# Expert tiles: 23 expert numbers read ahead of the first tile, and eight row buffers for six

## The chip, the cores and the metric

The kernel runs on one core of one Trainium2 chip. The time is the device time of one execution in microseconds (us). Before the change it is 282.64 us, the median of three runs (281.92 to 282.95).

## What is computed

The input `x` is 16 batches of 128 x 256 numbers. Each batch goes through a masked attention with 8 heads and a projection; the result is then treated as 2048 tokens of 256 values. A router picks one of 8 experts for every token, and the token passes through that expert alone (gate and up projection, silu, down projection), is weighted, and is added to `x`:

```python
x = x + ffn(cond(x, cond_2048, Wq, Wo), router_w, gate_w, up_w, down_w)
# inside ffn, one expert per token:
expert, weight = top_idx[:, 0], softmax(top_vals)[:, 0]
act = silu(x @ gate_w[expert].T) * (x @ up_w[expert].T)
out = weight * (act @ down_w[expert].T)
```

## The kernel before

The program has one hand-written instruction stream for each engine; the streams meet only at semaphores, and each engine takes its own instructions in order. The first part of the program, which the change does not touch, does attention for the 16 batches in a software pipeline of 20 steps and writes, for every token, one row of 521 numbers (hidden state, logits, weight, and the `x` to add) to `rows_dram`.

The second part sorts the tokens by expert. TensorE counts tokens (lines 588 to 590), VectorE turns the counts into a rank for every token and into a table that says which token stands in which place (lines 881 to 935). The places are cut into tiles of 128 rows, and a tile holds tokens of one expert only. With 2048 tokens and 8 experts, 23 tiles are always enough (`NS = 23`). Line 927 writes the expert's number of every tile to `expert_i`, a row of 23 integers in SBUF, and lines 932 and 935 write the lists of rows to fetch and to write back.

The third part is the loop over the 23 tiles. For tile n:

- GpSimd (POOL) fetches its 128 rows with an indirect DMA into the buffer `got[n % SRING]` (line 355). Its loop first issues `SRING` fetches; from then on it waits for the result of tile m (`y_done`, line 348), issues the write-back of tile m (line 351) and then the fetch of tile m + SRING into the buffer that has become free.
- TensorE transposes the rows (`turn_got`, line 615), ScalarE copies them (line 760), TensorE multiplies with the gate and up weights of the tile's expert (`gate_up`, line 624), ScalarE and VectorE make the activation (lines 766 and 944), TensorE transposes it (`turn_act`, lines 634 and 635), ScalarE copies it (lines 772 and 773), and TensorE multiplies with the down weights (`down`, lines 642 and 644). VectorE adds `x` and writes `y_sb[m % SRING]` (line 952).
- TensorE runs these four steps for four neighbouring tiles in one turn of its loop: `turn_got(n)`, `gate_up(n - 1)`, `turn_act(n - 2)`, `down(n - 3)`.

The weights of all experts lie in SBUF, and the number of the expert selects a slice of them. That number must be in a register of TensorE's sequencer, so `expert_of` (line 606) reads it from `expert_i` there: at the head of each turn of the loop once for `gate_up` and once for `down`, 46 reads in all. In the first turns there are none, one or one. `SRING = 6` stands at line 20.

Of the kernel before, what the change touches and what calls it, by code (L numbers as in the profile page):

```python
# [16 lines left out]
NEG = -1e30  # L17
NH = 8
DK = P // NH
SRING = 6  # L20

# [15 lines left out]
def adaln_ffn(nc, x, cond, wqT, wvT, woT, routerT, guT, dnT, out):  # L39
# [10 lines left out]
    NS = TOK // P + E - 1  # L50
# [10 lines left out]
    with ctx:  # L61
        def sb(name, shape, dt=F32):
            return ctx.enter_context(nc.sbuf_tensor(name, shape, dt))

        def sem(name):
            return ctx.enter_context(nc.semaphore(name))

        def sems(name, n):
            return [sem(f"{name}{i}") for i in range(n)]
# [79 lines left out]

        got = [sb(f"got{r}", [P, ROW]) for r in range(SRING)]  # L150
        gotT = sb("gotT", [P, 2, NT, P])
        silu = sb("silu", [P, 2, I])
        act_sb = sb("act_sb", [P, 2, I])
        actT = sb("actT", [P, 2, NT, P])
        y_sb = [sb(f"y_sb{r}", [P, T]) for r in range(SRING)]

# [65 lines left out]
        experts_found = sem("experts_found")  # L222
        got_in = sems("got_in", SRING)
        g_turned = sem("g_turned")
# [7 lines left out]
        y_done = sem("y_done")  # L232
        y_out = sems("y_out", SRING)

# [9 lines left out]
        def _(pool):  # L244
# [99 lines left out]

            for n in range(NS + SRING):
                c, m = n % SRING, n - SRING
                if m >= 0:
# [113 lines left out]
        def _(pe):  # L461
# [143 lines left out]
            def expert_of(n):  # L605
                return pe.value_load(expert_i[0:1, n:n + 1], min_val=0, max_val=E - 1)

            def turn_got(n):
                c = n % SRING
                pe.wait_ge(got_in[c], 16 * (n // SRING + 1))  # L610
                if n > 0:
                    pe.wait_ge(g_copied, n)
                for k in range(NT):
                    at = k * (P + E)
                    mm = t_.transpose(bank[0][:, k * P:(k + 1) * P], got[c][:, at:at + P], ident[:, :])  # L615
                mm.then_inc(g_turned, 1)

            def gate_up(n, e):
                m2 = n % 2
                pe.wait_ge(g_copied, n + 1)  # L620
                if n >= 2:
                    pe.wait_ge(act_done, n - 1)
                for k in range(NT):
                    mm = t_.matmul(bank[1 + m2][:, 0:I2], gotT[:, m2, k, :],  # L624
                                   gu_sb[:, k, bass.ds(e, 1), :].rearrange("p a i -> p (a i)"),
                                   start=(k == 0), stop=(k == NT - 1))
                mm.then_inc(gu_done, 1)

            def turn_act(n):
                m2 = n % 2  # L630
                pe.wait_ge(act_done, n + 1)
                if n > 0:
                    pe.wait_ge(a_copied, n)
                t_.transpose(bank[3][:, 0:P], act_sb[:, m2, 0:P], ident[:, :])
                t_.transpose(bank[3][0:IR, P:2 * P], act_sb[:, m2, P:I], ident[:, :]).then_inc(a_turned, 1)

            def down(n, e):
                m2 = n % 2
                pe.wait_ge(a_copied, n + 1)
                if n >= 2:  # L640
                    pe.wait_ge(y_done, n - 1)
                t_.matmul(bank[4 + m2][:, 0:T], actT[:, m2, 0, :],
                          dn_sb[:, bass.ds(e, 1), :].rearrange("p a t -> p (a t)"), start=True, stop=False)
                t_.matmul(bank[4 + m2][:, 0:T], actT[0:IR, m2, 1, :],  # L644
                          dn2_sb[:, bass.ds(e, 1), :].rearrange("p a t -> p (a t)"),
                          start=False, stop=True).then_inc(dn_done, 1)

            for n in range(NS + 3):
                if n >= 1 and n - 1 < NS:
                    e_up = expert_of(n - 1)  # L650
                if n >= 3:
                    e_down = expert_of(n - 3)
                if n < NS:
                    turn_got(n)
                if n >= 1 and n - 1 < NS:
                    gate_up(n - 1, e_up)
                if n >= 2 and n - 2 < NS:
                    turn_act(n - 2)
                if n >= 3:
                    down(n - 3, e_down)  # L660

        @block.scalar
        def _(act):
# [315 lines left out]
```

## Time and profile before

| what | us |
|---|---|
| median of three runs | 282.64 |
| the profiled execution's own time | 282.41 |
| its span (first to last instruction in the trace) | 280.6 |
| TensorE's wait from the end of the table's matmuls to the first tile | 5.42 |
| from the first tile's transposes to the last tile's | 66.47 |
| from the last tile's transposes to the end of the span | 16.37 |

The profile is of one execution. Its span is 1.8 us shorter than the time of the same execution, and that execution lies 0.23 us under the median. A row of the timeline gives the start and the length of an operation in us; in brackets stands how long the engine had been idle before it and what ended that. "issue" there means that the profile shows nothing that the engine waited for. The register reads on TensorE's sequencer are not counted as busy time; they stand apart, as `PEldq`, among the instructions of line 606.

### The profile page before, as it was taken

The numbers are of one execution on the slowest core, as the hardware profiler recorded it, in microseconds if no ns is written. First come the engines' busy times: TensorE is split into PE (matmuls) and PEld (weight loads), VectorE is DVE, ScalarE is ACT, GpSimd is POOL, SyncE is SP. The second block draws the span as 40 slices with busy tenths as digits, with TensorE's granted clock in tenths as the row PEclk, the third lists the DMA queues.
The fourth block names the chain that finished last, engine by engine and source line by source line (L and its number), as shares of the span: only waits on it lengthen the run. The fifth ranks groups of instructions, "written<-read, shape, count | busy, mean of one in ns | idle before, by whom it ended". The sixth has DMA issues, their size and how long they took to land.

```text
span 280.6 us, 5235 instructions
## 1 busy us (share of the span) xinstructions
PE 230.7 (82%) x1607; PEld 133.5 (48%) x1607; DVE 145.6 (52%) x366; ACT 134.0 (48%) x318; POOL 116.4 (41%) x213
## 2 busy tenths in 40 slices
PE   3173799999999999999999999721798899898980
PEld 1040465565556555664666644310455555465540
DVE  3874456677677767776778752255022222222230
ACT  1010146677767866777677778530232333232310
POOL 4771452554354325432501010025516656656441
PEclk9999999999999999999999999975599999999995
DMA  5999658767787969886864211010705344334210
GB/s 167 140 124 131 143 118 174 187 138 171 172 183 156 210 174 170 174 191 168 158 134 133 68 39 43 19 39 15 206 11 136 106 119 123 121 108 122 86 35 0
DMA packets 45067, 34.45 MB, mean 123 GB/s; under 512 B 5916, under 2 KB 43055, under 8 KB 45040
## 3 DMA queue, kind: packets, MB, share of 16 engines
q1 hardware_dynamic: 31408, 20.74, 34.7%
q10 hardware_dynamic: 10688, 5.13, 10.4%
q0 software_dynamic: 2944, 8.24, 10.1%
q8 instruction: 14, 0.23, 0.4%
q14 instruction: 13, 0.11, 0.2%
HBM read 16.97 MB, written 7.28 MB: 86 GB/s over the span
## 4 chain that ended last, share of the span: by engine, by line
PE 51%; issue 12%; POOL 11%; DVE 9%; DMA 7%; SPq 5%; ACT 2%; ACTq 0%; POOLq 0%; DVEq 0%
PE bank L526 11%; PE bank L502 10%; PE bank L514 8%; POOL out L351 5%; DVE row_max L806 4%; PE bank L548 4%; PE bank L624 4%; PE bank L556 4%; DMA got<-rows_dram,take_i 4%; PE bank L472 4%; SPq L376 3%; POOL got L355 3%; DMA x_sb<-in_x 2%; DVE ctx_sb L822 2%; DMA cond_all<-in_cond 1%
## 5 line engine op out<-in xcount | busy, mean ns | idle before, releaser
L806 DVE TENSOR_REDUCE row_max<-bank 128x2 f32<-128x512 f32 x128 | 87.7, 690 | 44.6 <-PE bank L502 44.3
L685 ACT ACTIVATE probs<-bank 128x512 f32<-128x512 f32 x128 | 76.1, 597 | 36.3 <-PE bank L514 33.9
L502 PE MATMUL bank<-stack 96*128 96x256 bf16 x256 | 53.7, 299 | 7.5 <-DMA stack<-parts 6.1
L514 PE MATMUL bank<-stack 99*128 99x256 bf16 x256 | 50.4, 279 | 0.2
L526 PE MATMUL bank<-probs,v_sb 128*32 128x256 f32 x512 | 40.8, 392 | 0.2 <-ACT probs L685 0.2
L502 PEld LDWEIGHTS bank<-stack 96*128 96x128 bf16 x256 | 22.4, 104 | 35.2 <-issue 17.4
L351 POOL DMA_INDIRECT out<-y_sb,put_i x23 | 23.2, 1007 | 28.5 <-DVE y_sb L952 15.0
L944 DVE SCALAR_TENSOR_TENSOR act_sb<-silu,got,bank 128x176 f32<-128x176 f32 x23 | 9.1, 398 | 47.3 <-ACT silu L766 40.8
L265 POOL TENSOR_TENSOR qm<-q_sb,cond_all 128x256 f32<-128x256 f32 x15 | 10.9, 725 | 54.0 <-ACT q_sb L670 54.0
L624 PE MATMUL bank<-gu_sb,gotT 128*128 x92 | 33.0, 482 | 0.0
L514 PEld LDWEIGHTS bank<-stack 99*128 99x128 bf16 x256 | 24.6, 100 | 7.4 <-issue 2.5
L760 ACT COPY gotT<-bank 128x256 f32<-128x256 f32 x23 | 8.6, 372 | 37.9 <-PE bank L615 28.8
L355 POOL DMA_INDIRECT got<-rows_dram,take_i x23 | 22.5, 980 | 9.2 <-issue 6.7
L472 PE MATMUL bank<-x_sb,wq_sb 128*128 128x256 f32 x32 | 14.1, 530 | 11.1 <-DMA x_sb<-in_x 6.1
L615 PE MATMUL bank<-ident,got 128*128 128x128 f32 x46 | 10.7, 318 | 11.2 <-DMA got<-rows_dram,take_i 8.9
L624 PEld LDWEIGHTS bank<-gu_sb,gotT 128*128 128x128 f32 x92 | 16.4, 199 | 5.8 <-issue 1.0
L670 ACT COPY q_sb<-bank 128x256 f32<-128x256 f32 x15 | 5.6, 372 | 26.2 <-PE bank L472 22.6
L766 ACT ACTIVATE silu<-bank 128x176 f32<-128x176 f32 x23 | 7.3, 317 | 21.6 <-PE bank L624 21.6
L526 PEld LDWEIGHTS bank<-probs,v_sb 128*32 128x32 f32 x512 | 10.2, 108 | 14.1 <-issue 10.1
L952 DVE TENSOR_TENSOR y_sb<-bank,got 128x256 f32<-128x256 f32 x23 | 9.8, 425 | 13.5 <-PE bank L644 8.7
L644 PE MATMUL bank<-dn_sb,actT 48*128 x46 | 16.0, 428 | 0.0
L293 POOL TENSOR_TENSOR earlier<-earlier,onehot 128x8 bf16<-128x8 bf16 x16 | 3.2, 197 | 27.4 <-DVE onehot L842 27.4
(111 smaller groups left out, 294.0 us busy)
## 6 DMA issues: line engine op xcount, KB each, us to landing
stack<-parts SPq DMA_DIRECT2D x126, 64.0 KB, 3.7
stack<-parts ACTq DMA_DIRECT2D x66, 64.0 KB, 3.5
gu_sb<-in_guT SPq DMA_DIRECT2D x8, 352.0 KB, 5.4
rows_dram<-h_sb SPq DMA_DIRECT2D x16, 132.5 KB, 2.9
x_sb<-in_x SPq DMA_DIRECT2D x16, 128.0 KB, 3.1
rows_dram<-in_x SPq DMA_DIRECT2D x16, 128.0 KB, 3.3
cond_all<-in_cond SPq DMA_DIRECT2D x12, 128.0 KB, 3.4
dn_sb<-in_dnT SPq DMA_DIRECT2D x4, 256.0 KB, 4.6
```

Source lines behind the costliest of these rows:

```text
L351: g.indirect_dma_start(out_rows, bass.IndirectOffsetOnAxis(ap=put_i[:, m:m + 1], axis=0), y_sb[c][:, :], None, bounds_check=TOK - 1, oob_i ...
L355: g.indirect_dma_start(got[c][:, :], None, rows_dram[:, :], bass.IndirectOffsetOnAxis(ap=take_i[:, n:n + 1], axis=0)).then_inc(got_in[c], 16)
L472: t_.matmul(bank[Q][:, 0:T], wq_sb[:, :], x_sb[:, b % NX, :], start=True, stop=True).then_inc(q_done, 1)
L502: mm = t_.matmul(bank[h % 2][:, q * T:(q + 1) * T], stack[k][0:ROWS, 0, h, q * P:(q + 1) * P], stack[k][0:ROWS, 1, h, :], start=True, stop ...
L514: mm = t_.matmul(bank[2 + h % 2][:, q * T:(q + 1) * T], stack[k][0:ROWS2, 0, h, q * P:(q + 1) * P], stack[k][0:ROWS2, 1, h, :], start=True ...
L526: mm = t_.matmul(bank[PV][c * VC:(c + 1) * VC, g * T:(g + 1) * T], v_sb[:, b % NV, k, HG * g + c, :], probs[:, HG * g + c, k, :], start=(k ...
L548: mm = t_.matmul(bank[POST][:, k * P:k * P + CX], ctx_sb[:, k, :], turn_rt[:, k, :], start=(k == 0), stop=(k == NT - 1), skip_group_check= ...
L556: t_.matmul(bank[POST][:, 0:HL], wo_sb[:, :], cx_sb[:, :], start=True, stop=True).then_inc(h_done, 1)
L624: mm = t_.matmul(bank[1 + m2][:, 0:I2], gotT[:, m2, k, :], gu_sb[:, k, bass.ds(e, 1), :].rearrange("p a i -> p (a i)"), start=(k == 0), st ...
L644: t_.matmul(bank[4 + m2][:, 0:T], actT[0:IR, m2, 1, :], dn2_sb[:, bass.ds(e, 1), :].rearrange("p a t -> p (a t)"), start=False, stop=True) ...
L685: a.activation(probs[:, h, :, :].rearrange("p k t -> p (k t)"), bank[2 + h % 2][:, 0:NT * T], ACT.Exp, scale=float(DK) ** -0.5).then_inc(e ...
L806: v.tensor_reduce(row_max[:, b % 2, :, h:h + 1], bank[h % 2][:, 0:NT * T].rearrange("p (q k) -> p q k", q=NT), AX.X, ALU.max).then_inc(max ...
```

## The change

`SRING` goes from 6 to 8: eight `got` buffers, eight `y_sb` buffers and the semaphores that belong to them. GpSimd's loop therefore issues eight fetches ahead of its first write-back. On TensorE all 23 expert numbers are read before the loop, each into a register of its own, and both users of a tile take that register. The waits ahead of it (lines 602 and 603), the order of the four steps and everything else stay.

```diff
-SRING = 6
+SRING = 8
...
+            experts = [expert_of(n) for n in range(NS)]
             for n in range(NS + 3):
-                if n >= 1 and n - 1 < NS:
-                    e_up = expert_of(n - 1)
-                if n >= 3:
-                    e_down = expert_of(n - 3)
                 if n < NS:
                     turn_got(n)
                 if n >= 1 and n - 1 < NS:
-                    gate_up(n - 1, e_up)
+                    gate_up(n - 1, experts[n - 1])
                 if n >= 2 and n - 2 < NS:
                     turn_act(n - 2)
                 if n >= 3:
-                    down(n - 3, e_down)
+                    down(n - 3, experts[n - 3])
```

## Rows read from the trace of the kernel before

**Rows 1.** The page's first line.

```profile
span 280.6 us, 5235 instructions
```

**Rows 2.** Busy by stretch: PE, PEld, DVE, ACT, POOL, then clock, DMA share, GB/s.

```profile
192.30:197.70 5.40, 0.04 (x2) 0.00 (x0) 0.80 (x5) 0.00 (x0) 3.14 (x3) 0.50 0.26 65
197.70:202.70 5.00, 4.19 (x11) 2.70 (x12) 0.11 (x1) 1.09 (x4) 2.84 (x3) 0.50 0.73 196
202.70:207.40 4.70, 4.28 (x18) 2.39 (x17) 1.08 (x3) 1.99 (x8) 0.00 (x0) 1.00 0.16 61
207.40:264.20 56.80, 52.19 (x217) 30.75 (x216) 15.21 (x37) 18.35 (x72) 34.79 (x35) 1.00 0.39 114
```

**Rows 3.** Waits of PE, 197 to 265: total us, times, longest.

```profile
PE bank L615 <- DMA got<-rows_dram,take_i: 8.9, 8, 5.4
PE bank L615 <- issue: 2.4, 4, 1.0
```

**Rows 4.** Timeline of PE ahead of and in the first turns: start, length, idle before.

```profile
191.57 0.77 PE L598 MATMUL bank<-cols,lo_hot 128*128 128x46 bf16 x16 [5.61 <-POOL lo_hot L337]
197.76 0.66 PE L615 MATMUL bank<-ident,got 128*128 128x128 f32 x2 [5.42 <-DMA got<-rows_dram,take_i]
199.17 0.69 PE L615 MATMUL bank<-ident,got 128*128 128x128 f32 x2 [0.75 <-DMA got<-rows_dram,take_i]
199.65 2.55 PE L624 MATMUL bank<-gu_sb,gotT 128*128 x4
...
204.55 0.41 PE L615 MATMUL bank<-ident,got 128*128 128x128 f32 x2 [0.42 <-issue]
...
207.44 0.44 PE L615 MATMUL bank<-ident,got 128*128 128x128 f32 x2
```

**Rows 5.** Timeline, ScalarE's copy of the first tile.

```profile
198.46 0.37 ACT L760 COPY gotT<-bank 128x256 f32<-128x256 f32 x1 [11.81 <-PE bank L615]
```

**Rows 6.** Timeline of PE, later tiles' transposes (tiles 10, 11 and 22).

```profile
226.62 0.44 PE L615 MATMUL bank<-ident,got 128*128 128x128 f32 x2
...
229.45 0.44 PE L615 MATMUL bank<-ident,got 128*128 128x128 f32 x2
...
264.23 0.44 PE L615 MATMUL bank<-ident,got 128*128 128x128 f32 x2 [0.48 <-DMA got<-rows_dram,take_i]
```

**Rows 7.** Line 606 (the reads): min/median/max ns, first and last start.

```profile
L606 PEldq TENSOR_LOAD <-expert_i x46: 294/300/492, 197.8 to 269.7; - x46
L606 PEldq FUSED_REGOPS  x46: 151/151/165, 198.3 to 270.2; - x46
L606 PEldq SEQ_ASSERT  x46: 18/18/32, 198.6 to 270.4; - x46
```

**Rows 8.** The same line in four short stretches, each with two neighbouring reads.

```profile
L606 PEldq TENSOR_LOAD <-expert_i x2: 296/297/298, 205.3 to 206.0; - x2
...
L606 PEldq TENSOR_LOAD <-expert_i x2: 296/302/308, 207.5 to 208.1; - x2
...
L606 PEldq TENSOR_LOAD <-expert_i x2: 297/304/310, 252.0 to 252.6; - x2
...
L606 PEldq TENSOR_LOAD <-expert_i x2: 296/298/300, 261.6 to 262.3; - x2
```

**Rows 9.** Timeline of VectorE: the expert numbers are written.

```profile
192.04 0.17 DVE L927 TENSOR_SCALAR expert_i<-expert_f 1x23 int32<-1x23 f32 x1
```

**Rows 10.** Timeline of POOL: the sixth fetch, then one write-back and one fetch.

```profile
200.47 0.95 POOL L355 DMA_INDIRECT got<-rows_dram,take_i  x1 [0.30 <-issue]
...
230.82 1.01 POOL L351 DMA_INDIRECT out<-y_sb,put_i  x1 [0.54 <-issue]
232.13 0.97 POOL L355 DMA_INDIRECT got<-rows_dram,take_i  x1 [0.30 <-issue]
```

**Rows 11.** The chain of waits, 257 to 266: a result is ready, a fetch lands.

```profile
258.12 0.03 POOLq L351
...
260.24 3.94 DMA got<-rows_dram,take_i
```

## The prediction

> **What bounds the kernel now.** I began with the page's first line for the span, 280.6 us [rows 1], and went straight to the end of the program, because the diff touches only what comes after the routing. The table of busy time by stretch [rows 2] splits that end. From 192.3 to 197.7 TensorE does nothing: it has finished the table and waits for the first rows. From 197.7 to 202.7 it works at a granted clock of 0.50, the lower of its two levels (1.2 GHz). From 202.7 on the clock is 1.00, and from 207.4 to 264.2 TensorE is busy for 52.19 of 56.80 us. So the tiles are bound by TensorE, with a remainder of waiting.
>
> The list of TensorE's waits says for what [rows 3]: the transposes of line 615 waited 8.9 us in 8 places for fetched rows and 2.4 us in 4 places for nothing that the profile shows. Of this 5.42 us is the wait for the very first rows [rows 4]; the rest is spread over the loop. The pace without a wait is seen between tiles 10 and 11: their transposes start at 226.62 and 229.45, so a tile is 2.83 us of TensorE's work, end to end [rows 6]. From tile 4 (207.44, rows 4) to tile 22 (264.23) there are 18 steps: 56.79 us, where 18 x 2.83 = 50.94 would do. The waits cost **5.85 us** there [rows 4, 6].
>
> Where do the reads of the expert numbers stand in this? They take no time of the matrix array; the sequencer that feeds it does them. In the loop it does two per turn while queued matmuls of 2.83 us run, and the step from tile 10 to 11 shows no gap for them. They show once: ahead of tile 3 the array stood for 0.42 us "issue" [rows 4]. The two reads of that turn were the first that came in a pair, behind an array that had little queued.
>
> **The change, part by part.** *Eight homes.* Now the fetch of tile m + 6 waits for the result of tile m. The chain of waits shows one such loop: the result is there at 258.12, and the fetch has landed at 260.24 + 3.94 = 264.18, 6.06 us later [rows 11]. The result of tile m is ready about when tile m + 4 is being transposed, so tile m + 6 is due two steps later, 2 x 2.83 = 5.66 us. The fetch misses it by some 0.4 us, and that is the kind of wait that adds up to 5.85. With eight homes the tile in question is due four steps later, 11.3 us, against the same 6.06: some 5 us to spare. The wait goes whole. What is late next could be GpSimd: a write-back and a fetch take 1.01 + 0.30 + 0.97 + 0.30 = 2.58 us with the shortest gaps [rows 10], under 2.83, so it keeps up with 0.25 us per tile in hand. The two additional fetches at the start follow the sixth, which ends at 201.42 [rows 10], with 1.25 us each (0.95 + 0.30): issued by 203.9, landed by about 208 at the pace of the chain, needed far later than that. Gain: −5.85 us, bounds 0 (another cause keeps the wait) and −5.85.
>
> *46 reads become 23, all ahead of the loop.* One read is three sequencer instructions: a load of 300 ns, an operation of 151 and an assertion of 18, together 0.47 us [rows 7]. But where two reads stand one behind the other, their loads start 0.7, 0.6, 0.6 and 0.7 us apart [rows 8], mean **0.65**; there are 21 such pairs in the loop. The difference is time between the instructions that no row counts.
>
> The Trainium skill has a rule for this gap ("Perfetto Trace Analysis", section "Per-engine timelines"): of an instruction that the sequencer does alone the profiler shows only the execution, and fetching, decoding and passing on are hidden. By that rule 0.47 is too small a price and the distance of starts is the right one; the trace agrees, 0.65 against 0.47.
>
> The 23 reads follow each other exactly as in those pairs, and everything behind them in TensorE's stream waits: the first transposes, and with them ScalarE's first copy and all four engines of the loop. They can start when `expert_i` is written, 192.04 + 0.17 = 192.21 [rows 9], with the table's matmuls done at 192.34 [rows 4]; I take 192.3. Then 23 x 0.65 = 14.95, and 0.2 for one slow first read (492 ns against 300, rows 7): the first transposes start at 192.3 + 15.15 = **207.45**, where they started at 197.76. The wait for the first rows covers 5.4 us of the reads; the other 9.7 us have no cover. Price: **+9.7 us**. Bounds: with 0.47 for a read the first tile starts at 192.3 + 10.8 = 203.1, +5.3; with the load alone, 0.30, at 199.2, +1.4; upward, 0.7 for each gives 208.6, +10.8. I take 0.65, since its rows are this very sequence.
>
> *What the loop gets back without reads.* The 0.42 us ahead of tile 3 goes. Ahead of tile 1 there were 0.75 us, ended by its rows' landing [rows 4]; these have now landed long before, but ScalarE's copy of tile 0, done at 198.83 [rows 5], still has to come between, so I count 0.2 of it. Everywhere else the reads were under matmuls and their removal is worth nothing. Gain: −0.6 us, bounds 0 and −1.2.
>
> *The clock.* TensorE waits 9.7 us longer, but it is at 0.50 already through the present wait [rows 2], so it has nothing to lose there. It rose at about 202.7, 4.9 us after the first transposes; I let it rise as long after the new start. Half rate costs half of those 4.9 us, so the bounds are −2.4 (no slow stretch) and +2.4 (one twice as long).
>
> On this the Trainium skill ("TensorE: Matmul & The Clock Gate", section "What's actually happening") says that the rise follows sustained work, and that its distance from the first matmul varies between runs. By that rule the 4.9 us is one draw, which no second run here shows; the sum by rows stays.
>
> **Sum.** +9.7 − 5.85 − 0.6 = +3.25 us on the profiled execution: its span 280.6 becomes 283.85, its time 282.41 becomes 285.7. The median of before lies 0.23 above that execution, so I expect **285.9 us**, 1.2% more. Put otherwise, the homes and the missing reads give back 6.45 us, so the first tile may start at 204.2 at the latest, and a read may cost (204.2 − 192.3) / 23 = 0.52 us; above that the change loses.
>
> **The rivals.** *Reads overlap in a row.* If the sequencer works on the next load while the last two instructions of the read before run, 23 reads take 23 x 0.30 = 6.9 us, the first tile starts at 199.2, and the time is 282.64 + 1.4 − 6.45 = 277.6 us: faster. It wins from 0.52 us per read downward. For it: loads into different registers need nothing of each other, and the row counts only 300 ns. Against it: in the 21 pairs of before the second load never ran under the first read.
>
> *A read costs what the rows count.* With 0.47 us the first tile starts at 203.1: 282.64 + 5.3 − 6.45 = 281.5 us, no change. For it: in the pairs the sequencer also feeds a full queue, which could be the hidden 0.18 us. Against it: the first reads, beside a nearly idle array, were not shorter (the shortest of all 46 loads is 294, the others 151 and 18).
>
> *The homes don't pay.* If fetches are late because DMA, not the home, is, the 5.85 us stay and the time is 285.9 + 5.85 = 291.8. For it: fetch and write-back come closer together at 2.83 us a tile. Against it: in that stretch the DMA engines are busy for a share of 0.39 at 114 GB/s, where the first fetches ran at 196 GB/s with 0.73 [rows 2].
>
> *The reads don't go where the text puts them.* If the compiler has too few registers for 23 values and reads again at each use, only the homes act: 282.64 − 5.85 = 276.8. Nothing in the profile speaks for it or against it.
>
> **How the numbers follow.** My forecast, slow reads and homes that pay, gets 0.74, with its own range of 283.5 to 288.5 (the clock's ±2.4 about 285.9). Reads that overlap get 0.09, reads at 0.47 0.09, homes that don't pay 0.05, reads not moved 0.03. Half a per cent, 1.4 us, is about what can be told from no change here. Faster by more than that: 0.09 + 0.03 = 0.12. Within it: 0.09. Slower: 0.74 + 0.05 = 0.79. For 8 in 10 the range takes in the forecast's and the reads at 0.47: 281.4 to 288.5.
>
> **What would show it.** Right: 23 loads of `expert_i` in a row between 192.3 and 207, 0.65 us apart; the first transposes of line 615 at about 207.5, their idle time not ended by a DMA; from the fifth tile on steps of 2.83 us without a wait for rows; last transposes at about 267.5. Wrong: a first tile before 204.2, or waits for rows in the loop as before.

## The result and the profile after

The changed kernel takes 285.62 us (median of four runs, 284.38 to 286.29), the kernel before beside it 282.28 (281.21 to 282.95). The ratio is 1.0109, 95% interval 1.0069 to 1.0149: slower, by 3.3 us.

The profiled execution of the changed kernel took 284.38 us, with a span of 282.6. That span is only 2.0 us over that of before, since everything ahead of the tiles, which the change does not touch, happened to be 1.1 us shorter in it: the table's matmuls end at 191.24 against 192.34. So the two traces are compared from the end of the table on. TensorE's timeline, lines of the table and of the transposes of tiles 0 to 5 and 22 (they answer to [rows 4, 6]; start, length, idle before):

```profile
190.47 0.77 PE L598 MATMUL bank<-cols,lo_hot 128*128 128x46 bf16 x16 [5.61 <-POOL lo_hot L337]
206.48 0.68 PE L615 MATMUL bank<-ident,got 128*128 128x128 f32 x2 [15.24 <-issue]
207.71 0.66 PE L615 MATMUL bank<-ident,got 128*128 128x128 f32 x2 [0.55 <-ACT gotT L757]
...
210.51 0.63 PE L615 MATMUL bank<-ident,got 128*128 128x128 f32 x2
...
212.53 0.38 PE L615 MATMUL bank<-ident,got 128*128 128x128 f32 x2
...
215.31 0.44 PE L615 MATMUL bank<-ident,got 128*128 128x128 f32 x2
...
218.14 0.44 PE L615 MATMUL bank<-ident,got 128*128 128x128 f32 x2
...
266.30 0.44 PE L615 MATMUL bank<-ident,got 128*128 128x128 f32 x2
```

The second line is the loss: the array idle for 15.24 us where it was idle for 5.42, and what ends it is no DMA any more but "issue", the engine's own sequencer. The lines from 215.31 on are the gain: from tile 4 to tile 22 there are now 50.99 us for 18 steps, 2.83 each, where there had been 56.79.

The list of TensorE's waits from 190 on says the same in sums. It answers to [rows 3]: of the waits for fetched rows none is left.

```profile
PE bank L615 <- issue: 15.2, 1, 15.2
PE bank L598 <- POOL lo_hot L337: 5.6, 1, 5.6
PE bank L615 <- ACT gotT L757: 0.6, 1, 0.6
```

What the sequencer does in the 15.24 us stands with line 606, whole run first, then a stretch of 1.1 us with two neighbouring reads; against [rows 7, 8].

```profile
L606 PEldq TENSOR_LOAD <-expert_i x23: 295/301/493, 191.2 to 205.8; - x23
L606 PEldq FUSED_REGOPS  x23: 146/146/165, 191.7 to 206.2; - x23
L606 PEldq SEQ_ASSERT  x23: 18/18/28, 191.9 to 206.4; - x23
...
L606 PEldq TENSOR_LOAD <-expert_i x2: 301/301/301, 197.4 to 198.1; - x2
```

The first load starts at 191.2 and the last at 205.8: 14.6 us for 22 steps, 0.66 each. The lengths in the rows alone (0.30 + 0.15 + 0.02) would have made 0.47.

By stretch, columns as in [rows 2], the clock is the third figure from the right, 0.50 or 1.00:

```profile
191.20:206.50 15.30, 0.06 (x3) 0.03 (x1) 0.80 (x5) 0.00 (x0) 7.87 (x8) 0.50 0.50 141
206.50:211.30 4.80, 4.25 (x11) 2.75 (x12) 0.19 (x1) 1.18 (x4) 0.00 (x0) 0.50 0.00 0
211.30:215.30 4.00, 4.00 (x18) 2.37 (x16) 1.00 (x3) 1.80 (x8) 0.00 (x0) 1.00 0.00 0
215.30:266.30 51.00, 51.00 (x217) 30.46 (x216) 14.81 (x36) 18.29 (x72) 32.81 (x33) 1.00 0.38 114
```

From 215.3 to 266.3 the array is busy for 51.00 of 51.00 us. All fetches issued ahead of the loop landed while TensorE was still reading: in the first tiles' two stretches DMA moved nothing.

### The profile page after: what moved, and what is told of

Same layout as the page of the kernel before. It is cut to its first block, busy times and chain, and to the rows that moved or that the text cites. A ratio compares the mean times of both kernels' runs of the same rounds, so it can differ in the third digit from the quotient of the medians.

```text
span 282.6 us, 5165 instructions
## 1 busy us (share of the span) xinstructions
PE 227.9 (81%) x1607; PEld 133.1 (47%) x1607; DVE 145.3 (51%) x366; ACT 133.9 (47%) x318; POOL 116.2 (41%) x213
## 4 chain that ended last, share of the span: by engine, by line
PE 65%; DVE 9%; issue 8%; SPq 5%; DMA 4%; POOL 3%; ACT 3%; ACTq 0%; POOLq 0%; DVEq 0%
PE bank L624 10%; PE bank L526 10%; PE bank L502 10%; PE bank L514 8%; PE bank L644 5%; DVE row_max L803 4%; PE bank L548 4%; PE bank L556 4%; PE bank L472 3%; SPq L376 3%; PE bank L642 3%; PE bank L615 3%; DVE ctx_sb L819 2%; DMA cond_all<-in_cond 1%; ACT probs L682 1%
## 5 line engine op out<-in xcount | busy, mean ns | idle before, releaser
L502 PE MATMUL bank<-stack 96*128 96x256 bf16 x256 | 52.8, 294 | 7.8 <-DMA stack<-parts 5.9
L615 PE MATMUL bank<-ident,got 128*128 128x128 f32 x46 | 10.7, 317 | 15.8 <-issue 15.2
L615 PEld LDWEIGHTS bank<-ident,got 128*128 128x128 f32 x46 | 5.1, 150 | 23.2 <-issue 23.2
```

Source lines behind the costliest of these rows:

```text
L502: mm = t_.matmul(bank[h % 2][:, q * T:(q + 1) * T], stack[k][0:ROWS, 0, h, q * P:(q + 1) * P], stack[k][0:ROWS, 1, h, :], start=True, stop ...
```

## The experiments

Each kernel was timed beside the kernel before on the same chip; of each the time, the ratio with its interval, and TensorE's timeline are told. Three stretches carry the comparison: from the table's end to the first transposes, from there to tile 4's, and from tile 4's to tile 22's.

| kernel | us | ratio to before | to first tile | tiles 0 to 4 | tiles 4 to 22 |
|---|---|---|---|---|---|
| before | 281.8 to 282.7 | 1 | 5.42 | 9.68 | 56.79 |
| the change | 285.62 | 1.0109 (1.0069 to 1.0149) | 15.24 | 8.83 | 50.99 |
| eight homes only | 275.84 | 0.979 (0.971 to 0.987) | 5.28 | 9.74 | 50.99 |
| reads ahead only | 289.37 | 1.027 (1.019 to 1.035) | 15.24 | 9.01 | 54.99 |
| six homes, one read | 280.91 | 0.995 (0.990 to 1.000) | not compared | not compared | not compared |
| one read a tile | 275.53 | 0.979 (0.972 to 0.987) | 5.33 | 8.94 | 51.00 |
| sixteen ahead | 280.87 | 0.997 (0.994 to 1.001) | 10.68 | 9.22 | 50.99 |
| seven homes, one read | 275.93 | 0.976 (0.971 to 0.980) | 5.33 | 8.96 | 50.99 |
| one wide load ahead | 275.42 | 0.977 (0.975 to 0.978) | 5.16 | 8.86 | 51.00 |
| bare loads ahead | 278.56 | 0.989 (0.979 to 0.999) | 8.68 | 8.78 | 51.00 |
| kept busy | 275.77 | 0.978 (0.973 to 0.983) | 2.22 after the useless matmuls | 8.98 | 51.00 |
| kept busy longer | 274.18 | 0.974 (0.968 to 0.979) | no wait shown | 7.51 | 50.99 |

(A "home" is one buffer of the ring that `SRING` counts: before and reads ahead only have six, and where the name says nothing else a kernel has eight. The three columns on the right are of one profiled execution each. The kernel before had a median of 282.28 beside the change, and of 281.8, 281.84 and 282.68 beside the three groups of experiments. The bare loads were timed twice only, the others four times or more.)

### The two parts of the change, each alone

Eight homes, reads as before:

```diff
-SRING = 6
+SRING = 8
```

> Eight homes, the reads left in the loop as before. Theory (the price of the change is the row of reads, its gain the homes): the first transposes start where they did, about 5.4 us after the table's matmuls, the loop's waits of 5.85 us go, the 0.42 us ahead of tile 3 stays: 282.3 - 5.85 = 276.4 us. Rival (the homes don't pay, fetches are late for another reason): 282.3 us. Rival (the steps of 2.83 us need the reads out of the loop): some gain, but steps over 2.83 us stay in the loop.

Measured: 275.84 us. The transposes of tiles 0, 3, 4 and 22, TensorE's timeline:

```profile
197.84 0.66 PE L615 MATMUL bank<-ident,got 128*128 128x128 f32 x2 [5.28 <-DMA got<-rows_dram,take_i]
...
204.69 0.41 PE L615 MATMUL bank<-ident,got 128*128 128x128 f32 x2 [0.58 <-issue]
207.58 0.44 PE L615 MATMUL bank<-ident,got 128*128 128x128 f32 x2
...
258.57 0.44 PE L615 MATMUL bank<-ident,got 128*128 128x128 f32 x2
```

The list of waits for the tiles, against [rows 3]:

```profile
PE bank L615 <- DMA got<-rows_dram,take_i: 6.1, 2, 5.3
PE bank L615 <- issue: 0.6, 1, 0.6
```

The start is where it was, the "issue" gap ahead of tile 3 is still there (0.58), and the 46 reads inside the loop do not disturb steps of 2.83 us. The homes bring 6.0 us, as the term of the sum said. Three of the four "issue" waits of [rows 3] (0.30, 1.04 and 0.60 us ahead of tiles 7, 9 and 16) went with the homes although all 46 reads stayed, so they were no cost of the reads; the one ahead of tile 3 stayed.

Reads ahead, six homes:

```diff
-SRING = 8
+SRING = 6
```

(against the changed kernel)

> 23 reads ahead of the loop, six homes. Theory: the first transposes start 15.2 us after the table, 9.7 us later than before; 0.6 us come back at tiles 1 and 3; the loop's waits for fetched rows stay at about 5.85 us: 282.3 + 9.7 - 0.6 = 291.4 us. Rival (reads overlap or are cheaper alone than beside the homes): under 288.

Measured: 289.37 us, 2 us under the number (the ratio's interval, 1.019 to 1.035 of 281.8, still reaches 291.6) and over the rival's. The timeline's first transposes, and the list of waits:

```profile
208.38 0.69 PE L615 MATMUL bank<-ident,got 128*128 128x128 f32 x2 [15.24 <-issue]
```

```profile
PE bank L615 <- issue: 15.2, 1, 15.2
PE bank L615 <- DMA got<-rows_dram,take_i: 2.9, 8, 0.5
PE bank L615 <- ACT gotT L757: 0.6, 1, 0.6
```

The start is exactly that of the changed kernel, so the reads cost the same with and without the homes. What is less than expected are the waits for rows: from tile 4 to tile 22 it takes 54.99 us, 4.0 over the unhindered pace, where before it was 5.8 over. To see whether the reads in the loop had lengthened those waits, six homes were also run with half the reads in the loop:

```diff
-SRING = 8
+SRING = 6
...
-            experts = [expert_of(n) for n in range(NS)]
+            AHEAD = 0
+            experts = [expert_of(n) for n in range(AHEAD)]
             for n in range(NS + 3):
+                if max(AHEAD, 0) < n <= NS:
+                    experts.append(expert_of(n - 1))
```

> Six homes, one read a tile in its turn (23 reads in the loop instead of 46). With 46 reads in the loop the waits for rows came to 5.8 us from tile 4 to tile 22, with none in the loop to 4.0 us. Theory (the fetches' own time scatters, reads have no part in it): the waits lie anywhere between 3.5 and 6.5 us, and only the 0.4 us ahead of tile 3 is sure to go: 281.8 - 0.4 = 281.4 us, give or take 1. Rival (each read in the loop lengthens the waits): half the reads, half the difference: 4.9 us of waits and 280.5 us.

Measured: 280.91 us, ratio 0.995 (0.990 to 1.000). The runs were scattered (277.19 to 281.64), and the profiled execution took the longest of these times, so its stretches are left out of the comparisons; its tiles 4 to 22 took 56.72 us. The time lies between the two expectations, and the interval holds both, so whether the reads have a part in the fetch waits stays open. The fetches themselves scatter within one execution, from 3.3 to 4.1 us between issue and landing with the reads ahead and six homes, from 3.3 to 5.8 with eight homes alone. That the 2 us are such a scatter between executions is likely but not shown: there is one trace of each kernel.

### Does the price go with the number of reads?

Sixteen ahead, seven in their turns:

```diff
-            experts = [expert_of(n) for n in range(NS)]
+            AHEAD = 16
+            experts = [expert_of(n) for n in range(AHEAD)]
             for n in range(NS + 3):
+                if AHEAD < n <= NS:
+                    experts.append(expert_of(n - 1))
```

> Eight homes, 16 reads ahead of the loop, the other 7 in the turns that need them. Theory (0.65 us for each read in a row, the first 5.4 us under the wait for the first rows): first transposes 0.2 + 16 x 0.65 = 10.6 us after the table, 5.1 us later than before: 282.3 + 5.1 - 6.45 = 281.0 us, just under the kernel before. Rival (a fixed cost of reading ahead, whatever the number): 285.6 as the changed kernel.

Measured: 280.87 us, and the start 10.68 us after the table, against 10.6 expected:

```profile
204.03 0.68 PE L615 MATMUL bank<-ident,got 128*128 128x128 f32 x2 [10.68 <-issue]
205.27 0.66 PE L615 MATMUL bank<-ident,got 128*128 128x128 f32 x2 [0.55 <-ACT gotT L760]
```

From 16 to 23 reads the start moves by 4.56 us, 0.65 for each; a fixed cost, whatever the number, is ruled out. Here what the homes give and what the reads take nearly cancel.

None ahead, one read for each tile in the turn of its `gate_up` (against the kernel with 16 ahead):

```diff
-            AHEAD = 16
+            AHEAD = 0
```

> Eight homes, each expert number read once, in the turn that first needs it, and kept in its register for the down step two turns later: 23 reads, all in the loop. Theory: the reads lie under 2.83 us of matmuls in each turn, the start is as before, and with one read fewer ahead of tile 3 its gap of 0.42 us goes too: 282.3 - 5.85 - 0.4 = 276.0 us. Rival (holding 23 registers or halving the reads is what matters): a time between this and the changed kernel's 285.6.

Measured: 275.53 us. The transposes of tiles 0, 2, 3 and 4 in the timeline:

```profile
197.08 0.66 PE L615 MATMUL bank<-ident,got 128*128 128x128 f32 x2 [5.33 <-DMA got<-rows_dram,take_i]
...
201.33 0.62 PE L615 MATMUL bank<-ident,got 128*128 128x128 f32 x2
203.19 0.38 PE L615 MATMUL bank<-ident,got 128*128 128x128 f32 x2
206.02 0.44 PE L615 MATMUL bank<-ident,got 128*128 128x128 f32 x2
```

From tile 3 on all steps are 2.83 us, and tile 3 starts without a wait, 1.86 us after tile 2 (2.55 before and with eight homes alone). So keeping a number in its register for the later turn costs nothing that the trace shows; that all 23 can be held at once without cost is shown by the changed kernel's own steps of 2.83. Reading each number once is worth 0.8 us over the first four tiles (8.94 against the 9.74 of eight homes alone), 0.7 of it in the step to tile 3. In time the two (275.53 and 275.84) can't be told apart.

The same with seven homes:

```diff
-SRING = 8
+SRING = 7
```

> Seven homes, one read a tile in its turn. Theory (a fetch takes about 6.1 us from the result that frees its home to the next transposes, and seven homes give it three steps, 8.5 us): no wait for rows is left, all steps 2.83 us, 275.5 us as with eight. Rival (eight are needed to cover the scatter of the fetches): some steps over 2.83 us, 276 to 278 us.

Measured: 275.93 us, every step from tile 4 on 2.83 us. One home more than six was enough here.

### What in a read costs

One load for all 23 registers, without the operation and the assertion, ahead of the loop:

```diff
-            experts = [expert_of(n) for n in range(NS)]
+            _, experts = nc.values_load_multi_w_load_instructions(expert_i[0:1, 0:NS], ...)
```

> Eight homes, all 23 numbers ahead of the loop as in the changed kernel, but with a single load of 23 registers and without the operation and the assertion of each read. Theory (the order ahead of the loop costs nothing, the 23 triples in a row do): one load lies under the 5.4 us wait for the first rows, the first transposes start where they did, 275.5 us. Rival (the load itself takes 0.30 us for each register): 23 x 0.30 = 6.9 us, first transposes 7.2 us after the table, 277.3 us. Rival (being ahead of the loop is what costs): 285.6.

Measured: 275.42 us. The load is one row, 2.28 us for 23 registers, over long before the first rows:

```profile
L648 PEldq TENSOR_LOAD <-expert_i x1: 2281/2281/2281, 192.0 to 192.0; - x1
...
197.29 0.69 PE L615 MATMUL bank<-ident,got 128*128 128x128 f32 x2 [5.16 <-DMA got<-rows_dram,take_i]
```

So reading ahead of the loop is not what costs; 23 separate reads in a row are. The changed kernel's idea, with its reads made in one instruction, is 10 us faster than the changed kernel, and as fast as eight homes alone.

23 separate loads, each without the operation and the assertion:

```diff
-            experts = [expert_of(n) for n in range(NS)]
+            experts = [nc.values_load_multi_w_load_instructions(expert_i[0:1, n:n + 1], ...)[1][0] for n in range(NS)]
```

> Eight homes, 23 separate loads ahead of the loop, without the operation and the assertion of each read. Theory (in a row each instruction pays its own time and a gap of 0.06 to 0.08 us): 0.38 us a load, 8.7 us in all, first transposes 8.9 us after the table, 281.8 + 3.5 - 6.3 = 279.0 us. Rival (loads that nothing uses at once overlap; the wide load took 2.3 us for 23 registers, 0.1 us each): the loads are done within the 5.4 us of waiting, 275.5 us.

Measured: 278.56 us, the start 8.68 us after the table (8.9 expected):

```profile
L648 PEldq TENSOR_LOAD <-expert_i x23: 296/302/497, 192.8 to 201.2; - x23
...
201.54 0.66 PE L615 MATMUL bank<-ident,got 128*128 128x128 f32 x2 [8.68 <-issue]
```

8.4 us for 22 steps, 0.38 a load: 0.30 of its own and a gap of 0.08. These loads into different registers did not overlap though nothing used them at once, and 0.28 of the 0.66 us of a read were the operation, the assertion and their gaps.

### The clock of the first tiles

One read a tile, and useless matmuls (128 x 128 by 128 x 256) on TensorE ahead of the table (5) and after it (7):

```diff
+            keep_warm(5)
             pe.wait_ge(cols_made, 1)
...
             mm.then_inc(table_done, 1)
+            keep_warm(7)
```

> Eight homes, one read a tile in its turn, and 12 matmuls without use on TensorE, 5 while it waits for the sorted tokens and 7 while it waits for the first rows. Theory (the first tiles pay for the lower clock, half of some 4.9 us): the clock is at its upper level by the first transposes or soon after, 275.5 - 2.4 = 273.1 us. Rival (the useless matmuls hold up the table's or the first transposes, or the clock doesn't rise): 275.5 us or more.

Measured: 275.77 us, nothing won. By stretch, and then the transposes of tiles 0 and 1 in the timeline:

```profile
188.80:195.80 7.00, 5.26 (x36) 4.01 (x34) 4.66 (x23) 0.00 (x0) 4.46 (x6) 0.94 0.01 2
195.80:199.90 4.10, 0.85 (x6) 0.61 (x6) 0.00 (x0) 0.37 (x1) 3.15 (x4) 1.00 0.68 179
199.90:203.40 3.50, 3.50 (x9) 2.05 (x8) 0.40 (x1) 1.06 (x3) 2.58 (x4) 0.51 0.70 211
```

```profile
198.06 0.41 PE L621 MATMUL bank<-ident,got 128*128 128x128 f32 x2 [2.22 <-DMA got<-rows_dram,take_i]
199.50 0.44 PE L621 MATMUL bank<-ident,got 128*128 128x128 f32 x2 [1.03 <-DMA got<-rows_dram,take_i]
```

The clock was up when the first rows came, but the matmuls had run out at 195.84. TensorE stood for most of the next 4.1 us, and then the clock fell to the lower level (0.51), just when the tiles' own work had begun. With 12 after the table and 2 more between tiles 0 and 1:

```diff
-            keep_warm(7)
+            keep_warm(12)
...
                     turn_got(n)
+                if n == 0:
+                    keep_warm(2)
```

> As the kernel kept busy, with 12 useless matmuls for 7 in the wait for the first rows, and 2 between the first and the second tile's transposes. With 7 TensorE had stopped 2.2 us ahead of the first transposes, and the clock, at its upper level from 188.8 on, was at the lower again from about 199.9 to 203.4. Theory (those waits are what it fell for): the clock stays up, the step from tile 1 to tile 2 takes about 1.6 us for 2.4 and that from tile 2 to tile 3 1.6 to 1.9, first to fifth tile under 7.6 us for 8.9: 275.5 - 1.5 = 274.0 us. Rival (it falls all the same, or the useless matmuls hold up real ones): 275.5 us or more.

Measured: 274.18 us; the clock stays at 1.00 in both stretches about the first tiles, and tile 4 starts 7.51 us after tile 0 (8.94 with one read a tile):

```profile
192.00:197.50 5.50, 5.48 (x33) 4.51 (x29) 1.01 (x7) 0.00 (x0) 3.10 (x3) 1.00 0.28 64
197.50:202.70 5.20, 5.04 (x23) 3.32 (x24) 0.55 (x2) 1.94 (x7) 3.82 (x5) 1.00 0.71 201
...
197.53 0.41 PE L621 MATMUL bank<-ident,got 128*128 128x128 f32 x2
...
205.04 0.44 PE L621 MATMUL bank<-ident,got 128*128 128x128 f32 x2
```

This is the fastest version run, 0.974 of before (0.968 to 0.979) and 11 us under the changed kernel. The 1.4 us over one read a tile are shown in one trace of each; in time the two intervals overlap.

## Why the prediction was right

Step by step, on the traces:

- **The row of reads, +9.7 us.** The first transposes came 15.24 us after the table, 15.1 forecast; that is 9.8 more than before. The rival in which reads overlap fell with the 23 bare loads, which did not overlap either; the rival of 0.47 us a read fell with the starts, 0.66 apart. The forecast's point of no gain, 0.52 us for each of 23 reads, is the same as 18 reads at 0.65; the kernel with 16 ahead, just under it, came out level with before (0.997).
- **The homes, −5.85 us.** 56.79 became 50.99, 5.8 less. Alone they bring 6.0 in time. Seven homes, three steps of 2.83, were already enough, as the 6.06 us of a fetch's round had said.
- **The first tiles, −0.6 us.** 9.68 became 8.83, 0.85 less: the wait ahead of tile 1 shrank from 0.75 to 0.55, that ahead of tile 3 went; the last 0.2 us lie in small parts in the steps to tiles 2, 3 and 4, and their cause is open.
- **The clock, 0.** It rose 4.8 us after the first transposes, 4.9 before. That these two agree is in part luck: in other kernels of the series it rose 5.6 us after the first transposes (16 ahead, 204.03) and 4.2 us after them (seven homes, 198.42). The bound of −2.4 was too wide on that side: with no lower clock at all the first tiles gained 1.4 us. The two stretches in which it rose, 16 ahead and then seven homes, clock third from the right:

```profile
209.53:210.03 0.50, 0.50 (x3) 0.26 (x2) 0.00 (x0) 0.00 (x0) 0.00 (x0) 0.89 0.00 0
...
202.42:202.92 0.50, 0.50 (x4) 0.29 (x3) 0.00 (x0) 0.09 (x1) 0.46 (x1) 0.83 0.55 142
```

- **The sum.** +9.8 − 5.8 − 0.85 = +3.2 us from the table's end on, +3.25 forecast, +3.3 in the medians. That closeness is partly luck: the price was 0.1 us too low and the gain of the first tiles 0.25 too small, and the four runs of the changed kernel spread over 1.9 us (284.38 to 286.29). The upper end of the forecast's own range does not follow from its terms: 285.9 + 2.4 is 288.3, not 288.5; nothing hangs on it.

The rival for which the profile of before had no evidence either way, namely that the compiler reads again at each use, did not happen: the trace has 23 loads, all ahead of the loop.

The change had two parts of opposite sign. It was not a trade: the reads already lay under matmuls, so taking them out of the loop could only save what they cost ahead of the first tiles (0.8 us between eight homes alone and one read a tile), and put in a row they had 5.4 us of cover for 15.2 us of work.

## What to carry to other kernels

Before moving small sequencer work "out of the loop", look whether it costs anything there. Here 46 reads under matmuls of 2.83 us a turn cost nothing from tile 4 on; 23 of them in a row ahead of the loop were all on the path, except for the 5.4 us that a wait covered. Price such a row by the distance of starts of two neighbours, not by the lengths of the rows. When a ring of buffers is short, count the buffer's round in steps of the loop: here 6.06 us did not fit into two steps (5.66) and fitted into three (8.5), and one buffer more was enough.

## What the runs showed that was not expected

One load instruction filled 23 registers in 2.28 us, 0.1 us each, where separate loads took 0.38. And a TensorE that had its upper clock lost it after a pause of 2.2 us and one of 1.0 us, with two transposes between them: useless matmuls that end too early gave nothing (275.77), and enough of them to reach the real work took 7.51 us for 8.94 in the first four tiles.
